# Moving a head's four factor exponentials and one copy to other steps of ScalarE

### Which function is being tuned?

```python
attn_scores = jnp.einsum('bhqd,bhkd->bhqk', q, k) / jnp.sqrt(jnp.float32(D))
time_diffs = jnp.abs(t[:, None] - t[None, :])
dp = jnp.clip(decay_params, 0.01, 0.9999)
decay_masks = dp[:, :, None, None] ** time_diffs[None, None, :, :]
decay_mask = jnp.einsum('hnqk,hn->hqk', decay_masks, softmax(mix_weights))
attn_probs = jax.nn.softmax(attn_scores * decay_mask[None], axis=-1)
out = jnp.einsum('bhqk,bhkd->bhqd', attn_probs, v)
```

### What does the change do?

The factors of heads 3 to 15 move from the ends of places 13, 14, 15 and 0 to the ends of places 7, 8, 10 and 11, ahead of the projections of their head; head 2 keeps its steps. With them moves the wait for the gathers of head k-2, from the projections to the first factor. The copy into `base` moves from the end of place 12 to the end of place 14. On GpSimd the work of a head begins one step later in its order, with two scalings to a step where there was one.

```diff
+def factor_at(t):
+    k, at = divmod(t + 41, T)
+    if 3 <= k < H and at in FACTOR_STEPS:
+        return k, FACTOR_STEPS.index(at)
+    k, at = divmod(t + 35, T)
+    return (k, at) if k == 2 and at < LV else None
+FACTOR_STEPS = (0, 1, 3, 4)
...
-                k, at = divmod(t + 34, T)
+                k, at = divmod(t + 33, T)
                 if 2 <= k < H:
-                    if at < LV:
-                        scale_factor(k, at)
-                    elif at < LV + V:
-                        high_part(k, at - LV)
-                    elif at < LV + 2 * V:
-                        low_part(k, at - LV - V, at - LV - V)
+                    if at < LV // 2:
+                        scale_factor(k, 2 * at)
+                        scale_factor(k, 2 * at + 1)
+                    elif at < LV // 2 + V:
+                        high_part(k, at - LV // 2)
+                    elif at < LV // 2 + 2 * V:
+                        low_part(k, at - LV // 2 - V, at - LV // 2 - V)
...
             def factor(k, v):
+                if k >= 3 and v == 0:
+                    wait_gathered(act, k - 2)
...
             def projections(k):
-                if k >= 2:
-                    wait_gathered(act, k - 2)
+                if k == 2:
+                    wait_gathered(act, 0)
...
                     if c == 3:
-                        k, at = divmod(t + 35, T)
-                        if 2 <= k < H:
-                            if at < LV:
-                                factor(k, at)
-                        if base_at(t) is not None:
-                            mixed(base_at(t))
+                        if factor_at(t) is not None:
+                            factor(*factor_at(t))
+                        if base_at(t - 2) is not None:
+                            mixed(base_at(t - 2))
```

### What did one profiled run look like?

One profiled execution on the slowest core, in us unless ns is written; L12 is line 12 of the kernel. 1 busy time (PEld: TensorE's weight loads), 2 busy tenths in 40 slices (PEclk: granted clock), 3 DMA queues, 4 the chain that ended last, 5 costly groups with the idle time before them and its releaser, 6 DMA issues.

```text
span 1044.9 us, 19144 instructions
## 1 busy us (share of the span) xinstructions
PE 970.9 (93%) x6694; PEld 535.6 (51%) x6694; DVE 828.7 (79%) x1490; ACT 837.6 (80%) x1602; POOL 399.2 (38%) x505
## 2 busy tenths in 40 slices
PE   3479999999999999999999999999999889999997
PEld 1244454444445444444444444444453367777885
DVE  4387898888888888888888888887887668686854
ACT  4327888888888888889888988886787779797985
POOL 0364444444454454445444444542116213131313
PEclk9668999999999999999999999998999899999998
DMA  3763536262553635254363525439230030304040
GB/s 96 132 116 58 116 63 117 60 119 59 100 103 67 125 61 117 58 104 90 69 128 69 104 60 113 85 75 200 54 110 4 1 82 5 89 3 90 1 92 11
DMA packets 32800, 83.66 MB, mean 80 GB/s; under 512 B 10952, under 2 KB 17744, under 8 KB 26304
## 3 DMA queue, kind: packets, MB, share of 16 engines
q1 hardware_dynamic: 31256, 79.99, 37.4%
q10 hardware_dynamic: 1448, 2.45, 1.1%
HBM read 15.98 MB, written 1.11 MB: 16 GB/s over the span
## 4 chain that ended last, share of the span: by engine, by line
PE 68%; ACT 20%; DVE 5%; issue 4%; ACTq 2%; DMA 1%; POOL 0%; SPq 0%; POOLq 0%; DVEq 0%
PE PV L820 19%; PE B L787 15%; ACT probs L664 15%; PE A L754 9%; PE A L935 3%; PE A L936 2%; PE B L935 2%; PE A L937 2%; PE B L937 2%; PE B L936 2%; ACT parts L549 2%; PE B L798 2%; PE B L725 1%; PE B L904 1%; DMA stageQ<-nmT 1%
## 5 line engine op out<-in xcount | busy, mean ns | idle before, releaser
L664 ACT ACTIVATE probs<-B 128x512 f32<-128x512 f32 x1024 | 533.4, 599 | 78.9 <-PE B L787 78.3
L1086 DVE TENSOR_REDUCE mx<-A 128x1 f32<-128x1024 f32 x256 | 313.3, 1224 | 125.0 <-PE A L754 123.4
L787 PE MATMUL B<-stageQ,stageK 50*128 50x512 f32 (+2 forms) x1280 | 371.4, 398 | 6.9 <-ACT probs L664 4.0
L754 PE MATMUL A<-stageK,stageQ 48*128 48x512 f32 (+2 forms) x1536 | 315.2, 381 | 6.1 <-DVE mx L1086 3.1
L787 PEld LDWEIGHTS B<-stageQ,stageK 50*128 50x128 f32 x1280 | 190.3, 192 | 179.7 <-ACT probs L664 112.5
L820 PE MATMUL PV<-probs,vh 128*32 128x512 f32 x2048 | 276.7, 613 | 0.0
L1093 DVE TENSOR_REDUCE mx<-A 128x1 f32<-128x896 f32 x256 | 276.4, 1080 | 0.0
L754 PEld LDWEIGHTS A<-stageK,stageQ 48*128 48x128 f32 x1536 | 192.1, 193 | 30.0 <-DVE mx L1098 6.6
L480 POOL CAST nmp<-nm 128x4 fp32r<-128x4 f32 x64 | 11.9, 186 | 346.7 <-DVE nm L1105 346.7
L798 PE MATMUL B<-ident,dm 64*128 64x64 f32 x512 | 122.2, 239 | 15.4 <-ACT nmT L647 10.0
L534 POOL TENSOR_TENSOR yacc<-yacc,ytmp 128x512 f32<-128x512 f32 x28 | 49.0, 1751 | 172.9 <-DVE ytmp L1210 172.8
(11 more groups left out here) (148 smaller groups left out, 990.8 us busy)
## 6 DMA issues: line engine op xcount, KB each, us to landing
stageK<-parts SPq DMA_DIRECT2D x62, 320.0 KB, 5.3
stageQ<-parts SPq DMA_DIRECT2D x63, 256.0 KB, 3.3
stageK<-parts SPq DMA_DIRECT2D x62, 160.0 KB, 5.7
stageQ<-parts SPq DMA_DIRECT2D x63, 128.0 KB, 3.6
stageQ<-nmT SPq DMA_DIRECT2D x256, 4.0 KB
parts<-in_w SPq DMA_DIRECT2D x2, 2048.0 KB, 9.8
stageQ<-parts SPq DMA_DIRECT2D x63, 64.0 KB, 3.2
gates_a<-scratch SPq DMA_DIRECT2D x2, 1536.0 KB, 14.1
```

The lines of the kernel that those rows point to most:

```text
L664: act.activation(probs[:, (BT * t + c) % PROBS, :], B[e % BRING][:, :], ACT.Exp)\
L754: return pe.matmul(out_, query_rows(k, i, v, DOT, P * r, P), key_rows(k, j, v, DOT, c0, cn), start=True, stop=True, skip_group_check=True)
L787: return pe.matmul(out_, key_rows(k, j, v, SHIFTED, P * r, P), query_rows(k, i, v, SHIFTED, c0, cn), start=True, stop=True, skip_group_che ...
L1086: dve.tensor_reduce(mx[:, n % 2, r, 0:1], A[0][:, :], AX.X, ALU.max).then_inc(a_free, 1)
```

### How fast was the old version?

| | before |
|---|---|
| time, median of 3 (lowest to highest) | 1045.05 us (1043.02 to 1045.41) |
| the profiled execution, and its span | 1046.69 us, 1044.9 us |
| TensorE busy, ScalarE busy, VectorE busy, GpSimd busy | 93%, 80%, 79%, 38% |
| chain of waits: TensorE, ScalarE, VectorE | 68%, 20%, 5% |
| `probs` exponential L664, mean of one | 599 ns |
| factor L549, copy into `base` L583, mean of one (300 to 400 us) | 739 ns, 723 ns |
| scaling on GpSimd L446, mean of one | 1279 ns |
| one head, from place 6 at 325.25 us to place 6 of the next | 46.10 us |
| a head's last gather issue L335, start (place 5 in the same stretch) | 370.3 us |

### What did the forecast say?

TensorE sets the head loop's pace, with ScalarE costing time only where it has other work; 0.42 us gained at place 13, the factors' 0.29 us gain and loss cancelling, over 14 heads gives 5.9 us: 1039.2 us, range 1035.5 to 1045.

### Faster or slower?

New time over old: 0.9947, so faster.

| | before | after |
|---|---|---|
| time, median of 11 (lowest to highest) | 1045.41 us (1042.25 to 1051.39) | 1040.11 us (1036.22 to 1045.19) |
| ratio after / before, 95% interval | | 0.9947 (0.9929 to 0.9964) |
| the profiled execution, and its span | 1046.69 us, 1044.9 us | 1041.41 us, 1039.6 us |

The change makes the kernel 0.53% faster, about 5.5 us; the interval reaches from 3.8 to 7.4 us.

What follows compares the result with a forecast made beforehand.

Steps and rivals of the forecast that it cites:

- The copy was said to cost 0.42 us ahead of place 13: Start of place 13: TensorE waits behind the copy into the base; moving it away gains 0.42 us a head.
- The copy was said to be free at the end of place 14: Ahead of place 15: ScalarE has idle time there, so a copy of about 0.7 us costs nothing.
- The factors' move was said to be neutral: Places 1 and 9: a factor removed ahead of place 1 gains 0.29 us, one put ahead of place 9 loses 0.29.
- The factor at the end of place 11: End of place 11: it falls into the 1.00 us ScalarE waits for the projections, so it should be free.
- A factor at the end of a step without further work: Plain steps: about 0.7 us fills ScalarE's 0.59 us idle time; costs only at starts of places 1, 5, 9, 13.
- The way to slower: First factor: gathers of head k-2 land 0.8 us late; 10.4 us lost, about 1049.5 us; slower given 0.09.
- GpSimd was said to lose nothing by its later start: GpSimd: starts later without waiting for factors singly; two early scalings of 1.28 us each; end about where it was.
- the sum: Head loop: net gain of about 0.42 us for each of 14 heads, 5.9 us.

### Why was the prediction right?

The main cause of the 5.3 us between the two medians is one wait in each of 13 heads. A head takes 16 steps, its places 0 to 15, with four exponentials of ScalarE in each. Before the change ScalarE made the copy into the base between the four exponentials of place 12 and the copies `pvs` and `nmT` that begin place 13, and TensorE stood for 0.44 us until `nmT` had left its bank. With the copy two steps later and the factors out of its way that wait is gone: TensorE waited for `nmT` 13 times for 4.0 us between 95 and 690 us, where it had waited 26 times for 9.7 us, and the 13 heads in the head loop took 594.4 us where they had taken 599.4. Neither move does it by itself: with the copy moved alone the 13 heads took 600.8 us, with all but the copy moved 599.7 us.

- The copy was said to cost 0.42 us ahead of place 13. Place 12 to 13 fell from 3.31 to 2.86 us, 0.45 us. Right.
- The copy was said to be free at the end of place 14. Place 14 to 15 stayed at 2.67 us. Right, but only because the factors had left, which the forecast did not say: with the copy moved alone, place 14 held a factor and the copy, place 14 to 15 grew to 3.16 us, and the kernel was not faster (ratio to before 1.0029, interval 0.9998 to 1.0059).
- The factors' move was said to be neutral, 0.29 us gained ahead of place 1 and 0.29 us lost ahead of place 9. Measured: 0.30 us gained and 0.31 us lost. With the factors and GpSimd's order changed and the copy left at place 12 the ratio to before was 1.0007 (0.998 to 1.0035), and there were again 26 waits for `nmT`, of 9.8 us. So the factors' move brings nothing by itself; it makes room for the copy.
- The factor at the end of place 11 was said to fall into the time that ScalarE waits for the projections. Place 11 to 12 took 3.74 us before and 3.75 us after, and the idle time of ScalarE there fell from 1.00 to 0.40 us. Right.
- A factor at the end of a step without further work was said to be free, and to cost only as the work right ahead of the copies of a place. Places 7 and 10, which got one, took about 2.67 us before and after. With the second factor one step later, behind the copies of place 9 and not ahead of them, place 8 to 9 fell to 2.87 us, no wait for `nmT` was left, and the kernel took 1037.77 us, a ratio to before of 0.991 (0.9876 to 0.9943). Right.
- The way to slower, a first factor that stands waiting for the gathers of head k-2, did not come. The view of the factor's line in after, 95 to 690 us, names no idle time of ScalarE before any of the 52:

```profile
L563 ACT ACTIVATE parts<-dist,dec x52: 742/742/747, 100.5 to 660.3; 128x512 f32<-128x512 f16 x52
its engine sat idle before it (us, times) until:
who waited for it (us, times):
```

- GpSimd was said to lose nothing by its later start. It now waits for the copy, 78.9 us in 13 waits, where it waited 66.5 us in 26 for the factors, but it ends no later: in one head its last operation on the variants ended 5.4 us after the start of place 8, where before it had ended 6.6 us after it. Between 95 and 690 us TensorE's matmuls have no wait for GpSimd or for the gathers. Right.

What was mis-sized is the count: the sum took 0.42 us for each of 14 heads, 5.9 us, but the copy of head 2 stands at step -4, before the first step, where none of the priced steps lies. 13 heads by 0.42 us are 5.5 us, and the 11 runs of each kernel give 5.5 us (3.8 to 7.4) by the ratio of 0.9947. That the median of 1040.11 us lies within 1 us of the forecast of 1039.2 us is in part luck: in the single traces of five variants the 32 steps behind these heads took from 90.4 to 96.4 us, a spread above the whole gain.

### What carries over to other kernels?

An engine that the pace-setting engine waits for now and then has two kinds of places: those where it has idle time left, in which an extra instruction is free, and those where the other engine waits for its next result, in which it costs time. Here 0.72 to 0.74 us of extra work cost nothing in places of the first kind, and 0.30 to 0.45 us in places of the second. Read the length of every step from the starts of one recurring row, find the steps that are longer than the plain one, and look at what stands right ahead of the result that is waited for. Move that instruction to a step that has idle time and no other extra; moving it onto one that is already filled only moves the wait, as it did when the copy was moved and the factors were not.

### What else the runs showed

An activation that waits for nothing began before the one ahead of it ended: in the run with the copy moved alone, the copy at 352.10 us began 0.12 us before the end of the factor (351.48 + 0.74 us). Four exponentials, a factor and a copy therefore made a step of 3.16 us there, although their lengths add up to 2.06 + 0.74 + 0.74 = 3.54 us. The Trainium skill says the same on the page "ScalarE: Activation LUTs", in "What ACT_TABLE_LOAD costs": back-to-back activations overlap by about 93 ns. The traces here agree in kind, but show about 120 ns, and the 3.16 us go by that.

The stretch around the last change of heads varies from one profiled execution to the next, and I had not expected it to be as large as the effect under study. From step 214 to step 246 the five kernels took 94.91 us (before), 90.43 (after), 93.58 (the copy moved alone), 96.39 (all but the copy moved) and 92.16 (the second factor behind the copies of place 9). TensorE waits there once for the row maxima that a DMA brings, between 700 and 740 us, first before, then after:

```profile
PE B L787 <- DMA stageQ<-nmT: 2.5, 1, 2.5
```

```profile
PE B L799 <- DMA stageQ<-nmT: 0.8, 1, 0.8
```

The granted clock from 690 to 740 us, the third column from the end, differs too, again before and then after:

```profile
690.00:740.00 50.00, 47.49 (x356) 23.14 (x348) 39.76 (x70) 37.34 (x77) 15.54 (x25) 0.93 0.59 128
```

```profile
690.00:740.00 50.00, 49.17 (x390) 24.68 (x386) 43.84 (x77) 40.85 (x83) 11.16 (x19) 1.00 0.59 131
```

After the wait of 2.5 us, which ended at 723.2 us, the granted clock was at the lower of its two levels for a while (1.2 GHz, shown as 0.50, from 726 to 732 us, a mean of 0.93 in the window); after that of 0.8 us it stayed at the higher one. The other three, in the order above, waited 1.1, 3.5 and 1.3 us and had 0.93, 0.90 and 0.97, so the length of the wait alone does not order them. A load of 2 MB of weights is issued a few steps earlier, in all five kernels; that it delays those rows was not tried. Why the wait differs, and whether any of the variants shifts it on average, stays open: there is one trace of each. The gain of the change does not hang on it, since it is read from the heads before it and from the times of 11 runs.
